# Projections spread three to a step, and the last stage's loads put behind the stores of the next step

## The chip, the cores and the metric

The kernel runs on one core of one Trainium2 chip. The metric is the time of one execution on the device, in microseconds. Three timed runs of the kernel before gave 2846.28, 2846.99 and 2849.72 us; their median is 2846.99 us.

## What is computed

The input x is 8 images of 512 channels by 128 rows by 128 columns, all in float32. Cut to what matters, the reference is:

```python
qkv = einsum('bchw,oc->bohw', x, qkv_w) + qkv_b      # 3 x 64 channels
q, k, v = split(qkv, 3, axis=1)
attn_h = softmax(einsum('bqhw,bkhw->bwqk', q, k))    # one 64x64 matrix for each column w
out_h  = einsum('bwqk,bkhw->bqhw', attn_h, v)
attn_v = softmax(einsum('bqhw,bkhw->bhqk', q, k))    # one 64x64 matrix for each row h
out_v  = einsum('bhqk,bkhw->bqhw', attn_v, v)
out = einsum('bchw,oc->bohw', gamma * (out_h + out_v), out_w) + out_b   # back to 512 channels
return out + x
```

## The kernel before, in words

**An image has two stages.** In the first, 16 *steps* of 8 rows each (ROWS, STEPS) load x, form q, k and v for those rows (`qkv`, line 389), and do the attention of each row. In the second, `middle`, TensorE transposes q and k from rows to columns in 8 passes i of 16 transposes (line 496; VectorE and ScalarE each copy half of them back, lines 782 and 622), and then 8 *turns* do the attention of the columns. S holds the sum of the two attentions.

**The output projection lags one image.** `project` (line 374) multiplies S of the image before by the output weights. It works in *units* of 8 rows; an image has 16 units, and each is cut in four parts o of 128 output channels. One call `project(b, s, o)` is four matrix multiplications of 512 columns. VectorE then adds bias and x to its result, in `add_x2` (line 704), in place, in one of four buffers x2[o], each 128 x 1024 floats (512 KB). Before, units 0 to 11 are projected inside the steps of the next image, units 12 to 15 in its `middle` (unit 12 behind passes 3, 5 and 7 and once more behind the first energies). There is one PSUM place for a projection, so `project` waits for the add before it (line 371).

**Rounds.** The steps go in rounds of four (ROUND). Step 0 of a round carries no projection. Steps 1, 2 and 3 carry a whole unit each: one part o behind each of the step's four pairs p of rows. So a round carries three units (BESIDE).

**The buffers of x.** x is read twice. For q, k and v, ScalarE issues loads of 1 MB each (line 553), two a step, two steps ahead. For the adds, SyncE issues loads of 512 KB (line 212). There is one set of x2, so for each o the order is: the add of unit n, the store of it (line 219), the landing of that store, the load for unit n+1, its landing, the add of unit n+1. SyncE does this for the four o in one program order, with a wait ahead of nearly each instruction: store 0, store 1, load 0, store 2, load 1, store 3, load 2, load 3. A load waits for its store to land (line 211), and whatever stands behind it in the queue waits with it.

**The last stage.** The projections of image 7 have no image to lie beside. They run alone at the end, 16 units, with SETS = 7 sets of x buffers. SyncE's program is then: the loads of units 1 to 6, and for each unit s four stores, followed (while s + 7 < 16) by four loads for unit s + 7 into the set just stored; each of these waits for its own store to land (`load_end`, line 238).

**VectorE in `middle`, before:** copies of passes 0 and 1, then the copy of the last step's row attention (`set_s`, line 724, which waits for line 409 on TensorE, placed behind pass 2), then the copies of passes 2 and on.

Of the kernel before, what the change touches and what calls it, by code (L numbers as in the profile page):

```python
# [15 lines left out]
OC = C // P  # L16
# [23 lines left out]
def axial_attention(nc, x, wqkv_t, qkv_b, wo_t, out_b, gamma, out):  # L40
# [17 lines left out]
    with ExitStack() as ctx:  # L58
# [114 lines left out]
        def opened(engine, *sems):  # L173

            for one in sems:
                engine.sem_inc(one, 1)

        def late_units(i):

            return [(1 + i // 2, 2 * (i % 2) + o) for o in range(2)] if i // 2 + 1 < LATE else []  # L180
# [17 lines left out]
        def _(sp):  # L198
# [33 lines left out]

            def load_end(s):
                for o in range(OC):
                    n = s % SETS
                    if s >= SETS:
                        sp.wait_ge(end_stored[n][o], stores(n, s // SETS))
                    sp.dma_start(x_end[n][o], xo[B - 1, o, :, s * ROWS * W:(s + 1) * ROWS * W])\
                      .then_inc(end_loaded[n][o], 16)

            sp.wait_ge(qkv_done, B * STEPS * PAIRS + 1)
            load_end(1)
            load_end(2)
            sp.wait_ge(eh_done, B * GROUPS + 1)
            for s in range(3, SETS):
                load_end(s)
            for s in range(STEPS):
                for o in range(OC):
                    sp.wait_ge(added, OC * ((B - 1) * STEPS + s) + o + 2)
                    sp.dma_start(yo[B - 1, o, :, s * ROWS * W:(s + 1) * ROWS * W], x_end[s % SETS][o])\  # L250
                      .then_inc(end_stored[s % SETS][o], 16)
                if s + SETS < STEPS:
                    load_end(s + SETS)
            for n in range(SETS):
# [105 lines left out]
        def _(pe):  # L360
# [53 lines left out]
            def step(b, s, lag, beside):  # L414

                t = b * STEPS + s
                for p in range(PAIRS):
                    if later(b) and not lag and p == 1:
                        for k in range(2):
                            pe.wait_ge(s_added[k], b * TURNS + 1)  # L420
                    qkv(b, s, p)
                    if lag and p == 2:
                        exps_t(b, s - 1)
                    if lag and p == 3:
                        apply_rows(b, s - 1)
                    if beside is not None:
                        project(b - 1, beside, p)

# [16 lines left out]
                last.then_inc(ev_done, 1)  # L445

            def round_of_steps(b, r):
                for u in range(ROUND):
                    step(b, r * ROUND + u, u > 0 or later(r), r * BESIDE + u - 1 if u > 0 else None)

# [30 lines left out]
            def middle(b, second):  # L481
# [4 lines left out]
                for i in range(NCG // 4):  # L486
# [41 lines left out]
            def image(b, second):  # L528
                if second:
                    for r in range(STEPS // ROUND):  # L530
                        round_of_steps(b, r)
                else:
                    for s in range(STEPS):
                        step(b, s, s > 0, None)
                middle(b, second)
# [155 lines left out]
        def _(dve):  # L691
# [35 lines left out]
            def step(b, s, lag, beside, kept=None):  # L727

                t = b * STEPS + s
                for p in range(PAIRS):  # L730
# [17 lines left out]
            def round_of_steps(b, r):  # L748
                for u in range(ROUND):
                    s = r * ROUND + u  # L750

                    kept = (b - 1) * KEPT + s - BESIDE if u > BESIDE or later(r) else None
                    step(b, s, u > 0 or later(r), r * BESIDE + u - 1 if u > 0 else None, kept)

# [43 lines left out]
            def middle(b, second):  # L798
                for q in (0, 2):
                    channels(b, 0, q)  # L800
                sums_rows(b, STEPS - 1)
                for q in (0, 2):
                    channels(b, 1, q)
                set_s(b, STEPS - 1, b * KEPT if second else None)
                for o, i0 in enumerate(EARLY_AT):
                    with dve.Fori(i0 - 1, i0 + 1) as i:
                        for q in (0, 2):
                            channels(b, i, q)
                    if second:
                        add_x2(b - 1, EARLY, o)  # L810
                dve.wait_ge(s_set, (b + 1) * STEPS + 1)
# [21 lines left out]
            def image(b, second):  # L833
                if second:
                    dve.wait_ge(oh_done[1], b * TURNS + 1)
                nc.vector.memset(bd, 0.0).then_inc(bd_zero, 1)
                if second:
                    round_of_steps(b, 0)
                    with dve.Fori(1, STEPS // ROUND) as r:
                        round_of_steps(b, r)  # L840
                else:
                    step(b, 0, False, None)
                    with dve.Fori(1, STEPS) as s:
                        step(b, s, True, None)
                middle(b, second)
# [45 lines left out]
```

## Time and profile before

| what | value |
|---|---|
| median of three runs | 2846.99 us |
| the profiled execution's own time | 2847.68 us |
| its span, first to last instruction | 2845.5 us |
| TensorE matmul busy | 2618.0 us, 92% |
| VectorE busy | 1454.9 us, 51% |
| ScalarE busy | 807.8 us, 28% |
| GpSimd busy | 533.4 us, 19% |
| moved by DMA | 809.36 MB, mean 284 GB/s |
| mean granted TensorE clock | 0.975 of full speed |

A busy share is an average over stages. In the profile's 40 slices TensorE is at 8 or 9 tenths everywhere but in the last two slices, where it falls to 6 and 3 tenths while the DMA engines stay at 9 or more; so the last stage has another limit than the rest. Between them the DMA figure swings from 246 GB/s to 332 GB/s within each image.

### The profile page before, as it was taken

The page shows a single profiled execution, that of the slowest core. Times are in us where ns is not written, and L with a number is a line of the kernel's source. Part 1 is how long each engine was busy: PE and PEld are TensorE (multiplying, and loading weights), DVE is VectorE, ACT ScalarE, POOL GpSimd, SP SyncE. Part 2 cuts the span into 40 slices and gives each one's busy share as a digit, 9 for nine tenths or more (in the row PEclk, how much of TensorE's full clock was granted, in tenths as well). Part 3 has the DMA queues.
Part 4 walks back from the last instruction along what each step waited for, and adds up shares of the span by engine and source line. Part 5 has one row for each costly group of instructions (what it writes and reads, how often), then busy time and mean ns, then how long its engine had stood idle before and what let it go on. Part 6 is the DMA issues. An engine that isn't in the chain of part 4 may idle for free.

```text
span 2845.5 us, 60252 instructions
## 1 busy us (share of the span) xinstructions
PE 2618.0 (92%) x21504; PEld 2386.3 (84%) x21504; DVE 1454.9 (51%) x2443; ACT 807.8 (28%) x1921; POOL 533.4 (19%) x609
## 2 busy tenths in 40 slices
PE   8998999999999999999999899999999999999863
PEld 8997999879998899978989789987899979988531
DVE  2226444574445644466444754448444574446752
ACT  1225222342223422243222422225222342223310
POOL 0001121121211211122111211112121221212330
PEclk9999999999999999999999999999999999999986
DMA  6550799879997799987999779997899878996899
GB/s 217 166 162 30 259 326 329 279 246 315 318 327 265 248 323 320 310 274 251 331 322 316 255 258 322 319 310 246 284 326 332 292 246 311 314 321 228 307 380 393
DMA packets 284130, 809.36 MB, mean 284 GB/s; under 512 B 20992, under 2 KB 21632, under 8 KB 283904
## 3 DMA queue, kind: packets, MB, share of 16 engines
q1 hardware_dynamic: 148736, 537.66, 51.9%
q10 hardware_dynamic: 135168, 268.45, 30.6%
q8 instruction: 170, 2.79, 0.4%
q14 instruction: 56, 0.46, 0.0%
HBM read 537.59 MB, written 268.44 MB: 283 GB/s over the span
## 4 chain that ended last, share of the span: by engine, by line
PE 43%; DMA 25%; issue 21%; DVE 6%; POOL 2%; ACT 1%; SPq 1%; POOLq 0%; DVEq 0%; ACTq 0%
PE psum L389 26%; DMA out<-x 17%; PE psum L374 8%; DMA x<-x 6%; DVE x L704 4%; PE psum L409 2%; POOL pr L321 1%; PE psum L443 1%; PE psum L496 1%; DMA out<-QK 1%; POOL s_hl L297 1%; PE psum L477 1%; PE psum L436 1%; DVE S L777 1%; PE psum L399 1%
## 5 line engine op out<-in xcount | busy, mean ns | idle before, releaser
L389 PE MATMUL psum<-wqkv,x 128*128 128x192 f32 x8192 | 1422.8, 329 | 11.1 <-DMA x<-x 9.9
L389 PEld LDWEIGHTS psum<-wqkv,x 128*128 128x128 f32 x8192 | 1350.7, 191 | 42.5 <-issue 11.3
L704 DVE SCALAR_TENSOR_TENSOR x<-psum,bias_o,x 128x1024 f32<-128x1024 f32 x480 | 615.1, 1283 | 309.6 <-DMA x<-x 175.6
L732 DVE TENSOR_TENSOR QK<-psum,bias_qkv 128x256 f32 (+1 forms) x512 | 216.9, 424 | 778.7 <-PE psum L389 778.7
L374 PE MATMUL psum<-s_hl,wo_hi 128*128 128x512 f32 (+1 forms) x1024 | 472.7, 462 | 130.3 <-DVE x L704 101.7
L589 ACT ACTIVATE pt<-psum 128x128 f32<-128x128 f32 x512 | 141.8, 277 | 1218.4 <-DVE QK L732 1217.0
L374 PE MATMUL psum<-s_hl,wo_lo 128*128 128x512 f32 (+1 forms) x1024 | 417.8, 408 | 0.0
L374 PEld LDWEIGHTS psum<-s_hl,wo_hi 128*128 128x128 f32 x1024 | 200.9, 196 | 199.7 <-DVE x L704 126.2
L276 POOL TENSOR_TENSOR pr<-pr,rs 128x256 f32<-128x256 f32 x128 | 78.5, 613 | 1366.4 <-DVE rs L716 1366.4
L297 POOL TENSOR_TENSOR s_hl<-S_late,s_hl (+1 forms) x182 | 231.7, 1273 | 289.3 <-ACT s_hl L567 245.3
L374 PEld LDWEIGHTS psum<-s_hl,wo_lo 128*128 128x128 f32 x1024 | 202.3, 198 | 24.5
L496 PE MATMUL psum<-ident,QK 128*128 128x128 f32 x1024 | 157.3, 311 | 11.6 <-DVE QK L782 11.6
L496 PEld LDWEIGHTS psum<-ident,QK 128*128 128x128 f32 x1024 | 154.0, 258 | 14.5 <-DVE QK L782 13.2
L477 PEld LDWEIGHTS psum<-V,pt 64*64 64x64 f32 x4096 | 134.7, 137 | 36.5 <-issue 25.0
L477 PE MATMUL psum<-V,pt 64*64 64x64 f32 x4096 | 152.6, 224 | 5.7 <-ACT pt L617 5.7
L321 POOL TENSOR_TENSOR pr<-pr,rs 128x256 f32<-128x256 f32 x128 | 78.1, 613 | 386.4 <-DVE rs L772 386.4
L409 PE MATMUL psum<-V,pt 128*128 128x128 f32 x1024 | 139.4, 278 | 0.0
L600 ACT ACTIVATE V<-psum,bias_v 128x512 f32<-128x512 f32 (+1 forms) x128 | 93.2, 728 | 151.2 <-PE psum L436 151.2
L724 DVE COPY S<-psum 128x512 f32 (+1 forms) x128 | 88.5, 691 | 92.9 <-PE psum L409 92.9
L297 POOL TENSOR_TENSOR s_hl<-S,s_hl (+1 forms) x74 | 94.1, 1272 | 216.7 <-ACT s_hl L567 201.4
L409 PEld LDWEIGHTS psum<-V,pt 128*128 128x128 f32 x1024 | 133.8, 189 | 0.0
L567 ACT ACTIVATE s_hl<-S_late (+1 forms) x182 | 114.8, 631 | 50.1 <-PE psum L374 30.5
(40 smaller groups left out, 1743.9 us busy)
## 6 DMA issues: line engine op xcount, KB each, us to landing
x<-x ACTq DMA_DIRECT2D x256, 1024.0 KB, 7.6
x<-x SPq DMA_DIRECT2D x480, 512.0 KB, 6.3
out<-x SPq DMA_DIRECT2D x480, 512.0 KB, 6.9
QK<-x SPq DMA_DIRECT2D x32, 512.0 KB, 9.2
out<-QK SPq DMA_DIRECT2D x32, 512.0 KB, 8.8
wqkv<-wqkv_t SPq DMA_DIRECT2D x1, 384.0 KB, 7.1
V<-wo_t SPq DMA_DIRECT2D x2, 128.0 KB, 8.0
bias_qkv<-qkv_b SPq DMA_DIRECT2D x1, 64.0 KB, 7.0
```

The costliest lines, as they stand in the source:

```text
L297: nc.gpsimd.tensor_tensor(parts[other, :], held[half, bass.ds(at * PAIRS, PAIRS), :] .rearrange("p j w -> p (j w)"), parts[half, :].bitcas ...
L321: nc.gpsimd.tensor_tensor(pr[k][:], pr[k][:], rs[k][:].unsqueeze(2).broadcast_to([P, GPAIRS, D]), ALU.mult).then_inc(h_norm, 1)
L374: last = nc.tensor.matmul(to[:, a, :], w[:, o * P:(o + 1) * P], s_hl[:, bass.ds(t & 1, 1), a, :], start=(k == 0), stop=(k == 1))
L389: last = nc.tensor.matmul(bank[p % 2][:, r * 3 * D:(r + 1) * 3 * D], x1[slot][:, k, at:at + W], wqkv[:, k, :], start=(k == 0), stop=(k == ...
L409: last = nc.tensor.matmul(ov_ps[:, j * W:(j + 1) * W], bd[:, j, :], V[:, bass.ds(s, 1), :, j, :].rearrange("p o w c -> p (o w) c"), start= ...
L477: last = nc.tensor.matmul(oh_bank[k][half, w * D:(w + 1) * D], pt[k][half, at, :], V[half, :, col // 2, :, col % 2], start=True, stop=True)
L496: last = nc.tensor.transpose(ch_bank[q][:, c * P:(c + 1) * P], QK[:, ch // D, :, ch % D], ident[:])
L567: nc.scalar.activation(s_hl[half, bass.ds(t & 1, 1), a, :].rearrange("p o n -> p (o n)"), held[half, bass.ds(at * PAIRS, PAIRS), :] .rearr ...
L589: nc.scalar.activation(v_t[:, 2 * p % PAIRS:2 * p % PAIRS + 2, 2 * p // PAIRS, :], bank[p % 2][:, 0:6 * D].rearrange("p (r d) -> p r d", r ...
L600: nc.scalar.activation(V[:, bass.ds(s, 1), :, :, :].rearrange("p o w j c -> p j (o w) c"), vt_ps[:].rearrange("p (j w c) -> p j w c", j=PA ...
L704: nc.vector.scalar_tensor_tensor(out=x_in, in0=ps.rearrange("p a n -> p (a n)"), scalar=bias_o[:, o:o + 1], in1=x_in, op0=ALU.add, op1=ALU ...
L732: nc.vector.tensor_tensor(QK[:, :, bass.ds(s * ROWS + 2 * p, 2), :], bank[p % 2][:, 0:6 * D].rearrange("p (r q d) -> p q r d", r=2, q=3)[: ...
```

## The change: what it does

It has three parts.

1. **Spreading.** The 48 projections of units 0 to 11 are numbered in order, n = 4 x unit + o. Step s takes numbers 3(s-1) to 3(s-1)+2, behind its pairs p = 0, 1 and 2; step 0 takes none, and the last three (unit 11, o = 1, 2, 3) go behind passes 0, 1 and 2 of `middle`. VectorE's adds follow the same list. So each step from 1 to 15 has three projections, and none has four.
2. **VectorE's `middle`.** The passes are now one loop. `set_s` of the last step stands behind the copies of pass 2 and the add of unit 11's last part, where it stood ahead of the copies of pass 2. This holds for the first image too.
3. **The last stage.** The loads for unit s - 1 + 7 are placed behind the stores of unit s, one load behind each store, where the four loads for unit s + 7 stood behind the four stores of unit s.

VectorE's loops over steps and passes are also written out.

```diff
+        def beside_of(s):
+            return [divmod((s - 1) * BESIDE + n, OC) for n in range(BESIDE)] if s > 0 else []
...
             for s in range(STEPS):
                 for o in range(OC):
                     sp.wait_ge(added, OC * ((B - 1) * STEPS + s) + o + 2)
                     sp.dma_start(yo[B - 1, o, :, s * ROWS * W:(s + 1) * ROWS * W], x_end[s % SETS][o])\
                       .then_inc(end_stored[s % SETS][o], 16)
-                if s + SETS < STEPS:
-                    load_end(s + SETS)
+                    if s > 0 and s - 1 + SETS < STEPS:
+                        load_end(s - 1 + SETS, o)
...
-                    if beside is not None:
-                        project(b - 1, beside, p)
+                    for unit, o in beside[p:p + 1]:
+                        project(b - 1, unit, o)
...
+                    if second and i < BESIDE:
+                        project(b - 1, *beside_of(STEPS)[i])
                     if second and i in EARLY_AT:
                         project(b - 1, EARLY, EARLY_AT.index(i))
...
-                    for r in range(STEPS // ROUND):
-                        round_of_steps(b, r)
+                    for s in range(STEPS):
+                        step(b, s, s > 0, beside_of(s))
...
-                    if beside is not None:
-                        add_x2(b - 1, beside, p)
+                    for unit, o in beside[p:p + 1]:
+                        add_x2(b - 1, unit, o)
...
-                for q in (0, 2):
-                    channels(b, 0, q)
-                sums_rows(b, STEPS - 1)
-                for q in (0, 2):
-                    channels(b, 1, q)
-                set_s(b, STEPS - 1, b * KEPT if second else None)
-                for o, i0 in enumerate(EARLY_AT):
-                    with dve.Fori(i0 - 1, i0 + 1) as i:
-                        for q in (0, 2):
-                            channels(b, i, q)
-                    if second:
-                        add_x2(b - 1, EARLY, o)
+                for i in range(NCG // 4):
+                    for q in (0, 2):
+                        channels(b, i, q)
+                    if i == 0:
+                        sums_rows(b, STEPS - 1)
+                    if second and i < BESIDE:
+                        add_x2(b - 1, *beside_of(STEPS)[i])
+                    if i == 2:
+                        set_s(b, STEPS - 1, b * KEPT if second else None)
+                    if second and i in EARLY_AT:
+                        add_x2(b - 1, EARLY, EARLY_AT.index(i))
```

**TensorE, image 1, the end of step 1 and the start of step 2, before.** `x_3` and `x_0` are the buffers of the 1 MB loads, `s_hl` is S split in two parts, `pt` and `QK` belong to the row attention.

```order
L389 MATMUL psum<-wqkv,x_3 128x192 x8
L409 MATMUL psum<-V,pt 128x128 x4
L374 MATMUL psum<-s_hl,wo_hi 128x512
L374 MATMUL psum<-s_hl,wo_lo 128x512
L374 MATMUL psum<-s_hl,wo_hi 128x512
L374 MATMUL psum<-s_hl,wo_lo 128x512
L436 MATMUL psum<-ident,pt 128x128 x4
L443 MATMUL psum<-QK 64x64 x8
L389 MATMUL psum<-wqkv,x_0 128x192 x8
```

The same place now (the projection's line is 379 in the changed kernel):

```order
L394 MATMUL psum<-wqkv,x_3 128x192 x8
L414 MATMUL psum<-V,pt 128x128 x4
L441 MATMUL psum<-ident,pt 128x128 x4
L448 MATMUL psum<-QK 64x64 x8
L394 MATMUL psum<-wqkv,x_0 128x192 x8
L379 MATMUL psum<-s_hl,wo_hi 128x512
L379 MATMUL psum<-s_hl,wo_lo 128x512
```

The fourth projection of step 1 has gone from behind its last pair to behind the first pair of step 2; each later one moves on in the same way.

**VectorE, `middle` of the images from 1 on, now.** `QK` copies are those of the passes, two a pass; `x_1` to `x_3` are the adds of unit 11, `x_0` the first of unit 12; `S` is `set_s`.

```order
L785 COPY QK<-psum 128x128x4 x2
L717 TENSOR_REDUCE sm<-pr 128x4
L719 RECIPROCAL rs<-sm 128x4
L707 SCALAR_TENSOR_TENSOR x_1<-psum,bias_o,x_1 128x1024
L785 COPY QK<-psum 128x128x4 x2
L707 SCALAR_TENSOR_TENSOR x_2<-psum,bias_o,x_2 128x1024
L785 COPY QK<-psum 128x128x4 x2
L707 SCALAR_TENSOR_TENSOR x_3<-psum,bias_o,x_3 128x1024
L727 COPY S<-psum 128x512
L785 COPY QK<-psum 128x128x4 x2
L707 SCALAR_TENSOR_TENSOR x_0<-psum,bias_o,x_0 128x1024
```

The copy into S has moved from ahead of the third pair of QK copies to behind it, and the three adds of unit 11 are new here.

**SyncE, the start of the last stage's stores, before** (`x2_0` to `x2_3` are set 0, `x1_0` and `x1_1` hold set 1):

```order
L250 DMA out<-x2_3 128x1024
L238 DMA x2_0<-x 128x1024
L238 DMA x2_1<-x 128x1024
L238 DMA x2_2<-x 128x1024
L238 DMA x2_3<-x 128x1024
L250 DMA out<-x1_0 128x1024 x2
L250 DMA out<-x1_1 128x1024 x2
```

and now:

```order
L255 DMA out<-x2_3 128x1024
L255 DMA out<-x1_0 128x1024
L241 DMA x2_0<-x 128x1024
L255 DMA out<-x1_0 128x1024
L241 DMA x2_1<-x 128x1024
L255 DMA out<-x1_1 128x1024
L241 DMA x2_2<-x 128x1024
L255 DMA out<-x1_1 128x1024
L241 DMA x2_3<-x 128x1024
```

A store of the next unit now stands ahead of each load, and four stores lie between a set's store and the load that waits for it.

## Rows read from the trace of the kernel before

**Rows 1.** Windows, eight bare steps, then the steps of images 1, 5, 6. Columns in row one.
```profile
core 0: us, PE busy (x) PEld busy (x) DVE busy (x) ACT busy (x) POOL busy (x), PEclk, DMA share, GB/s
81.89:184.44 102.55, 102.55 (x754) 100.20 (x754) 29.93 (x72) 23.12 (x64) 4.89 (x9) 1.00 0.53 165
...
285.80:547.20 261.40, 251.04 (x1686) 236.47 (x1686) 118.85 (x189) 60.22 (x149) 46.80 (x52) 0.99 0.90 306
...
1653.42:1916.93 263.51, 252.69 (x1687) 237.73 (x1687) 118.92 (x189) 60.29 (x149) 46.80 (x52) 0.99 0.89 305
1996.18:2253.58 257.40, 249.45 (x1688) 234.87 (x1687) 118.89 (x189) 60.28 (x149) 46.82 (x52) 1.00 0.92 314
```

**Rows 2.** Windows, the four steps of one round in image 1.
```profile
298.20:314.70 16.50, 16.50 (x114) 15.50 (x110) 8.46 (x13) 4.15 (x11) 3.15 (x3) 1.00 0.78 247
314.70:331.20 16.50, 16.50 (x114) 15.50 (x110) 8.36 (x14) 4.15 (x11) 3.15 (x3) 1.00 0.91 316
331.20:350.10 18.90, 16.77 (x114) 15.48 (x110) 9.10 (x14) 2.88 (x9) 1.17 (x2) 1.00 0.97 339
350.10:362.90 12.80, 12.80 (x98) 12.52 (x94) 4.08 (x10) 4.09 (x11) 3.70 (x4) 1.00 0.99 348
```

**Rows 3.** Waits, whole span: engine, line, waited for, total us, times, longest.
```profile
DVE x L704 <- DMA x<-x: 175.6, 98, 4.6
...
PE psum L374 <- DVE x L704: 101.7, 79, 4.7
...
PE psum L496 <- DVE QK L782: 11.6, 8, 1.5
```

**Rows 4.** Timeline around the third unit of a round: start, us, engine, work, [idle, releaser].
```profile
338.40 1.28 DVE L704 SCALAR_TENSOR_TENSOR x<-psum,bias_o,x 128x1024 f32<-128x1024 f32 x1 [3.32 <-DMA x<-x]
...
339.74 0.51 PE L374 MATMUL psum<-s_hl,wo_hi 128*128 128x512 f32 x1 [2.13 <-DVE x L704]
```

**Rows 5.** Timeline of SyncE's queue over two units of that round.
```profile
303.64 3.79 SPq L219 DMA_DIRECT2D out<-x  x2
...
324.43 0.96 SPq L219 DMA_DIRECT2D out<-x  x2
332.57 0.36 SPq L212 DMA_DIRECT2D x<-x  x1
333.18 1.03 SPq L219 DMA_DIRECT2D out<-x  x1
...
335.00 0.87 SPq L219 DMA_DIRECT2D out<-x  x1
```

**Rows 6.** DMA, window 298 to 363: issues, KB each, median us to landing.
```profile
x<-x ACTq DMA_DIRECT2D x8, 1024.0 KB, 8.5
out<-x SPq DMA_DIRECT2D x12, 512.0 KB, 7.5
x<-x SPq DMA_DIRECT2D x12, 512.0 KB, 7.1
```

**Rows 7.** Timeline, transposes after the steps of image 1.
```profile
554.56 1.09 PE L409 MATMUL psum<-V,pt 128*128 128x128 f32 x8
...
555.75 0.69 DVE L724 COPY S<-psum 128x512 f32<-128x512 f32 x1 [3.45 <-PE psum L409]
...
557.19 1.00 PE L496 MATMUL psum<-ident,QK 128*128 128x128 f32 x5 [1.54 <-DVE QK L782]
```

**Rows 8.** Windows of the last stage: all, two steps of it, its tail.
```profile
2672.00:2845.50 173.50, 91.33 (x322) 56.91 (x322) 82.23 (x66) 21.39 (x36) 40.84 (x32) 0.76 0.99 384
2734.00:2745.00 11.00, 6.46 (x17) 4.16 (x17) 5.28 (x5) 1.26 (x2) 2.55 (x2) 0.66 1.00 386
2745.00:2756.00 11.00, 6.04 (x16) 3.70 (x16) 4.99 (x4) 1.26 (x2) 2.55 (x2) 0.81 0.99 378
...
2810.00:2842.00 32.00, 0.13 (x1) 0.00 (x0) 1.28 (x1) 0.00 (x0) 0.00 (x0) 0.55 1.03 420
```

**Rows 9.** Windows, a stretch behind a wait of TensorE in image 3.
```profile
1154.40:1157.70 3.30, 3.30 (x12) 3.30 (x11) 1.28 (x1) 0.00 (x0) 0.00 (x0) 0.50 0.93 257
```

More of the change, by code:

```diff
@@ L229, in _, with load_end @@
                 step(b, STEPS - 1, (b + 1, 0))
-            def load_end(s):
-                for o in range(OC):
[L235 to L243, printed above, removed]
+            def load_end(s, o):
+                n = s % SETS
+                if s >= SETS:
+                    sp.wait_ge(end_stored[n][o], stores(n, s // SETS))
+                sp.dma_start(x_end[n][o], xo[B - 1, o, :, s * ROWS * W:(s + 1) * ROWS * W])\
+                  .then_inc(end_loaded[n][o], 16)
+            sp.wait_ge(qkv_done, B * STEPS * PAIRS + 1)
+            for s in range(1, 1 + AHEAD):
+                for o in range(OC):
+                    load_end(s, o)
             sp.wait_ge(eh_done, B * GROUPS + 1)
-            for s in range(3, SETS):
-                load_end(s)
+            for s in range(1 + AHEAD, SETS):
+                for o in range(OC):
+                    load_end(s, o)
             for s in range(STEPS):
@@ L445, in step @@
                 last.then_inc(ev_done, 1)
-            def round_of_steps(b, r):
-                for u in range(ROUND):
-                    step(b, r * ROUND + u, u > 0 or later(r), r * BESIDE + u - 1 if u > 0 else None)
             def energies(b, i, k):
@@ L529, in image @@
                 if second:
-                    for r in range(STEPS // ROUND):
-                        round_of_steps(b, r)
+                    for s in range(STEPS):
+                        step(b, s, s > 0, beside_of(s))
                 else:
                     for s in range(STEPS):
-                        step(b, s, s > 0, None)
+                        step(b, s, s > 0, [])
                 middle(b, second)
@@ L752, in round_of_steps @@
                     kept = (b - 1) * KEPT + s - BESIDE if u > BESIDE or later(r) else None
-                    step(b, s, u > 0 or later(r), r * BESIDE + u - 1 if u > 0 else None, kept)
+                    step(b, s, u > 0 or later(r), beside_of(s), kept)
             def shifted(b, i, k):
@@ L837, in image @@
                 if second:
-                    round_of_steps(b, 0)
-                    with dve.Fori(1, STEPS // ROUND) as r:
+                    for r in range(STEPS // ROUND):
                         round_of_steps(b, r)
                 else:
-                    step(b, 0, False, None)
-                    with dve.Fori(1, STEPS) as s:
-                        step(b, s, True, None)
+                    for s in range(STEPS):
+                        step(b, s, s > 0, [])
                 middle(b, second)
```

## The prediction

> **What bounds the kernel now.** I read the windows by stage first, then the waits, then the timeline of one round. In the stretches of the steps TensorE is busy 250 of 260 us [rows 1]: it sets the pace there. What it could do without waiting comes from image 0, whose steps carry no projection: eight of them take 102.55 us [rows 1], 12.82 each. A step with four projections takes 16.50 when nothing waits [rows 2], so one projection costs (16.50 - 12.82) / 4 = 0.92 us. Sixteen steps with 48 projections should take 205.1 + 44.2 = 249.3 us. The seven stretches (images 1 to 7, from 257.40 to 263.51 [rows 1]) take 1825.6 together, against 7 x 249.3 = 1745. **About 81 us are lost in the steps.**
>
> The round shows where: its third unit's step takes 18.90 instead of 16.50 [rows 2]. VectorE stands 3.32 us before the add of o = 0 for x to land, and TensorE 2.13 us for that add [rows 4]. This comes once in nearly every round, 28 in all. Over the whole span the adds wait 175.6 us for x and TensorE 101.7 us for adds [rows 3], the last stage included. The last stage is different: TensorE is busy 91 of 173.5 us, DMA share 0.99 at 384 GB/s [rows 8].
>
> **Why the third unit waits.** SyncE's program for a unit is a chain. Two consecutive units started their stores at 303.64 and 324.43 [rows 5], though the second one's first add was due a step of 16.5 later, at 320.1: its store stood behind load 3, which waited for store 3. When it is behind, a unit's chain is: store 0 lands, load 0, store 2 (332.57 to 333.18), store 3 (335.00) [rows 5], that lands, load 3, the next store 0. That is two landings plus 0.6, 1.8 and some 1.2, about 4: 2 x 7.5 [rows 6] + 4 = 19. The steps with a unit ask for one every 16.5. So the second unit falls behind and the third stalls; the bare step lets the chain catch up.
>
> **The change, spreading.** The same 48 projections, none added; only three per image (7 x 3 x 0.92 = 19 us of work) move from the steps into `middle`, which costs what it saves. What goes is the burst: without a wait a round is 4 x 12.82 + 12 x 0.92 = 62.3 us, so a unit falls due every 20.8 us, against a chain of 19. I put the adds on a time line (steps of 15.6, the first three pairs 3.6 apart; zero is the end of the first unit's add 0): unit A ends its adds at 0, 3.6, 7.3 and 15.6, B at 19.2, 22.9, 31.2 and 34.8, C at 38.5, 46.8, 50.4 and 54.1, then A again at 62.4. With landings of 7.5 (store) and 7.1 (load) [rows 6]: A's store 3 goes at 15.6, so load 3 at 23.1 and B's store 0 at 23.7 (wanted 19.2); B's load 0 at 31.2 brings x for C at 38.3. C's add 0 would start at 37.2: 1.1 us late. No projection follows it before the next step, and VectorE's next work (the q, k copy of pair 3) comes 2.6 us after the projection, of which the add takes 1.3: 1.3 are free, so this lateness just costs nothing. Every other add has 2 to 6 us to spare by the same reckoning. The wait thus shrinks from 3.3 us to about the edge of zero.
>
> Two bounds. At best all 81 us go. At worst for this mechanism the landings grow, since the load gets even: x1's 8 MB and 24 transfers of 512 KB are 21 MB a round, 336 GB/s at 62.3 us. The fullest steps of today reach 339 and 348 at shares of 0.97 and 0.99 [rows 2], and the row at 316 has 0.91. So the DMA engines would be at about 97%, and landings scatter. With each landing 1 us longer C would be late by 4 and a round keeps 2 to 3 us, that is, nothing is gained. I take between: 0.9 us kept per round, 25 us in all, nearer the good end because the landings of rows 6 were already taken at these shares. Gain 55, ends 0 and 81. A part of it is clock: behind a wait of 3.3 us in image 3 the granted clock was 0.50 for a stretch of 3.3 us [rows 9], its lower level of 1.2 GHz, which cost half of it; these stretches are in the 81.
>
> Queues: the split of S (ScalarE, GpSimd) stays in its steps, and every projection that moves moves later, so s_hl is ready earlier relative to it. ScalarE's split of a round's third unit waits for the last projection of its first, now behind pair 0 of the same step, ahead of the pair after which ScalarE splits: free. In `middle` ScalarE's split of unit 13 now waits for unit 11's last part, some 2 us, with its copies of pass 3 behind it; TensorE needs those only at pass 4, 4 us on: free. The written-out loops of VectorE, 51% busy, I cost at 0, within 5 either way.
>
> **VectorE's `middle`.** In all eight images TensorE stands 1.5 us before pass 3, since the QK copies of pass 2 stand behind the copy into S, which waits for line 409 [rows 7]. That copy is now behind them. 11.6 us [rows 3] go. What could be late next: the three new adds, 1.28 us each. Pass i is 2.4 us of transposes plus 0.9 of projection, and VectorE's work in it 2 x 0.69 + 1.28 + at most 0.69 = 3.35. It fits just; with the 1.1 us of line 409 pass 2 has more. Gain 11, ends 5 and 12.
>
> **The last stage.** Today it moves 378 to 386 GB/s where loads and stores alternate by fours (11.0 us a unit of 4.19 MB), while the tail of stores alone runs at 420 [rows 8]. The loads of units 7 to 15 and as many stores are 9 x 4.19 = 37.7 MB: 99 us at 382, 90 at 420. If the dip comes from few transfers in flight around the switch, it goes: -9. If it comes from reads and writes mixing, it stays or, with every load now between two stores, grows: I bound it by the same size, +9. The share is 1.00 through the dips, which speaks for the second. I take -3.
> By the Trainium skill ("DMA: Bandwidth & Descriptors", section Bandwidth) transfers between HBM and SBUF are bound at about 358 GB/s by the HBM side; by that rule this term would be 0 and the sum 3 us higher. The trace does not bear it out: its tail ran at 420 [rows 8]. The HBM Reference of the skill (section Specifications) gives about 425 for a core that streams alone, and the 420 agree.
>
> **Sum.** 2847.7 (the profiled execution, 0.7 above the median) - 55 - 11 - 3 = 2778.7; on the median's footing 2778.
>
> **Rivals.** (1) *The DMA engines are full, the wait only moves.* For it: shares of 0.94 and up, above. Against: the bare step runs at 0.99 with the same landings. Then the steps gain 0 to 20, the rest 14: 2822, from 2813 to 2833. (2) *Slower: SyncE's chain becomes the pace of the whole round.* The bare step no longer lets it catch up, so once two landings plus 4 exceed 20.8 us, every unit is late and the delay never drains; it costs more than today's round (65.2, that is 21.7 a unit) once a store takes over 8.9 us to land. At 9.3 the chain is 22.6, the round 67.8: +2.6 x 28 = 73, less 14: 2906. For it: single 1 MB loads already take 8.5 [rows 6]. Against: 7.5 is today's median in the crowded steps. (3) *It doesn't do what it says*: TensorE waits at another place, as behind pass 3, for VectorE held up by C's add; then about half of the 55 is gained, 2805, inside my range.
>
> **How the numbers follow.** Forecast (with 3 in its range) 0.74, its own range 2755 to 2810; rival 1 0.18; rival 2 0.05; 0.03 for no visible change by sums that cancel. The range 2752 to 2824 reaches into rival 1. About 0.2% (5.7 us) is what a measurement of this kernel tells from none: faster 0.92, same 0.03, slower 0.05.
>
> **What would show it.** Right: steps of 15.6 us without the 18.9; the stretch of an image's steps near 250 us; DMA share there about 0.95 and even; adds' wait for x in the steps below 1 us each, mostly at C's add 0; no idle before pass 3; eight transfers of the last stage in under 11 us. Wrong: store landings above 8.9 us, SyncE never idle on adds in the steps, or last-stage windows below 378 GB/s.

## The result, and the profile after

The changed kernel takes 2735.28 us (median of four runs, 2734.86 to 2740.31) against 2846.64 for the kernel before: a ratio of 0.961, with a 95% interval from 0.960 to 0.963. It is 111 us faster. The forecast was 2778 with a range from 2752; the direction was right, the size was short by 43 us, and the time lies below the range. The range was also narrower than its own terms: their best ends, 81, 12 and 9 us, give 2745. The profiled execution took 2735.39 us, its span is 2732.9.

First the windows of the steps in the changed kernel, one row for each of images 1, 5 and 7, and below them one whole step with three projections and two whole rounds. The columns are those of [rows 1].

```profile
core 0: us, PE busy (x) PEld busy (x) DVE busy (x) ACT busy (x) POOL busy (x), PEclk, DMA share, GB/s
284.60:530.80 246.20, 245.59 (x1677) 233.40 (x1675) 116.73 (x186) 60.23 (x149) 46.86 (x52) 1.00 0.92 317
...
1591.20:1837.40 246.20, 245.59 (x1678) 233.39 (x1674) 116.74 (x186) 60.17 (x149) 46.87 (x52) 1.00 0.93 319
...
2243.70:2489.90 246.20, 245.59 (x1678) 233.38 (x1675) 116.71 (x186) 59.97 (x149) 46.88 (x52) 1.00 0.90 310
312.60:328.20 15.60, 15.60 (x110) 14.79 (x106) 7.59 (x12) 4.18 (x11) 3.15 (x3) 1.00 0.93 315
312.00:374.30 62.30, 62.30 (x425) 59.20 (x424) 30.28 (x49) 15.40 (x38) 11.73 (x13) 1.00 0.95 326
374.30:436.60 62.30, 62.30 (x426) 59.20 (x424) 30.36 (x49) 15.39 (x38) 12.29 (x14) 1.00 0.98 340
```

These rows show that TensorE has nothing left to wait for. An image's steps take 246.1 or 246.2 us in every image; three projections have gone to `middle` (2.8 us), so this answers to 249.0, against the 249.3 that the prediction called unwaited and the 257 to 264 of [rows 1]. TensorE is busy in all of a round's 62.3 us. The DMA share of 0.95 to 0.98 in these rounds is what the prediction expected, without the harm it expected from it.

The waits of the changed kernel, over the whole span, answer to [rows 3]:

```profile
DVE x L707 <- PE psum L379: 183.9, 249, 6.9
...
PE psum L379 <- DVE x L707: 30.6, 62, 2.5
DVE x L707 <- DMA x<-x: 28.6, 26, 2.2
```

The adds' wait for x has gone from 175.6 to 28.6 us, TensorE's for the adds from 101.7 to 30.6, and what VectorE waits for now is the projection. In the steps of images 1 to 7 only 2.7 us of waiting for x are left, at three adds, and TensorE waits for no add there; the rest lies in the turns and the last stage. There is no row any more for a transpose (line 497 here) waiting on a QK copy.

The landings, in a window of two rounds of the changed kernel (issues, KB, median us from issue to landing), and then the same window, 350 to 474, of the kernel before:

```profile
x<-x ACTq DMA_DIRECT2D x16, 1024.0 KB, 8.3
x<-x SPq DMA_DIRECT2D x24, 512.0 KB, 6.2
out<-x SPq DMA_DIRECT2D x24, 512.0 KB, 6.4
```

```profile
x<-x ACTq DMA_DIRECT2D x15, 1024.0 KB, 7.9
x<-x SPq DMA_DIRECT2D x24, 512.0 KB, 7.0
out<-x SPq DMA_DIRECT2D x24, 512.0 KB, 7.5
```

SyncE's transfers, which lie on the chain, land sooner than before (6.2 and 6.4 against 7.0 and 7.5), and the 1 MB loads, which are issued two steps ahead, land later (8.3 against 7.9). The window flatters the change a little: over all steps of images 1 to 7 the medians are 6.4 (loads) and 6.6 (stores) against 7.0 and 7.4, and 8.2 against 7.7 for the 1 MB loads.

The last stage: the whole of it, two stretches where loads and stores alternate, in the changed kernel, against [rows 8].

```profile
2570.50:2732.90 162.40, 96.43 (x256) 55.24 (x256) 81.65 (x65) 20.14 (x32) 40.87 (x32) 0.71 1.00 404
2630.00:2641.00 11.00, 7.84 (x18) 4.46 (x18) 5.57 (x5) 2.52 (x4) 3.05 (x3) 0.66 1.03 420
2641.00:2652.00 11.00, 7.95 (x19) 4.81 (x18) 5.51 (x5) 1.26 (x2) 2.67 (x3) 0.66 1.03 419
```

The dips to 378 are gone. The stage starts at 371 GB/s in its first 20 us (362 before), and then runs at 412 to 420 until the last transfers are out; its mean is 404 against 384.

**Where the 112.6 us of span went.** I took the stages from the first and last instruction of each in both traces. Moved work is the three projections an image that have gone from the steps to behind the passes, 7 x 3 x 0.92 = 19.3 us.

| stage | before | after | difference |
|---|---|---|---|
| steps of images 1 to 7 | 1825.8 | 1723.1 | -102.7, of which 19.3 is moved work |
| transposes of images 1 to 7 | 165.8 | 172.2 | +6.4, with 19.3 of moved work |
| the same of image 0 | 21.7 | 20.0 | -1.7 |
| turns of images 1 to 7 | 397.7 | 390.5 | -7.2 |
| from the last turn to the end | 170.7 | 162.3 | -8.4 |
| the rest of image 0 | | | +1 |

So the steps gave 83 us, the transposes 15 (19.3 - 6.4 + 1.7) and the last stage 8. The 7 of the turns are no gain of the change as far as these traces tell: three kernels below (the new last stage alone, the halved loads, and load 3 moved) have the turns' work as it was and take 386 to 390 us for them as well. So 397.7 is the long one; the mean granted clock in its turns is 0.961, in those of the changed kernel 0.982.

### The profile page after: what moved, and what is told of

It reads as the page before. It is cut to its first block, busy times and chain, and to the rows that moved or that the text cites. A ratio compares the mean times of both kernels' runs of the same rounds, so it can differ in the third digit from the quotient of the medians.

```text
span 2732.9 us, 58696 instructions
## 1 busy us (share of the span) xinstructions
PE 2595.8 (95%) x21504; PEld 2376.6 (87%) x21504; DVE 1463.1 (54%) x2443; ACT 809.4 (30%) x1921; POOL 534.4 (20%) x609
## 4 chain that ended last, share of the span: by engine, by line
PE 69%; issue 19%; DMA 4%; DVE 3%; POOL 2%; ACT 1%; POOLq 0%; SPq 0%; DVEq 0%; ACTq 0%
PE psum L394 43%; PE psum L379 12%; PE psum L414 4%; PE psum L448 3%; DMA out<-x 3%; PE psum L497 2%; PE psum L441 2%; POOL pr L326 1%; DMA out<-QK 1%; POOL s_hl L302 1%; DVE x L707 1%; PE psum L478 1%; PE psum L404 1%; DVE S L780 1%; DMA x<-x 1%
## 5 line engine op out<-in xcount | busy, mean ns | idle before, releaser
L735 DVE TENSOR_TENSOR QK<-psum,bias_qkv 128x256 f32<-128x256 f32 x512 | 217.3, 424 | 769.0 <-PE psum L394 769.0
L379 PE MATMUL psum<-s_hl,wo_hi 128*128 128x512 f32 (+1 forms) x1024 | 474.5, 463 | 53.3 <-DVE x L707 30.6
L727 DVE COPY S<-psum 128x512 f32<-128x512 f32 x128 | 88.5, 692 | 69.4 <-PE psum L414 69.4
## 6 DMA issues: line engine op xcount, KB each, us to landing
out<-QK SPq DMA_DIRECT2D x32, 512.0 KB, 12.1
```

What stands on the lines that cost most here:

```text
L379: last = nc.tensor.matmul(to[:, a, :], w[:, o * P:(o + 1) * P], s_hl[:, bass.ds(t & 1, 1), a, :], start=(k == 0), stop=(k == 1))
L735: nc.vector.tensor_tensor(QK[:, :, bass.ds(s * ROWS + 2 * p, 2), :], bank[p % 2][:, 0:6 * D].rearrange("p (r q d) -> p q r d", r=2, q=3)[: ...
```

## The parts by themselves

The first four kernels each make one part of the change in the kernel before.

**Spreading alone.** The changed kernel with both other parts undone; VectorE's loops stay written out. SyncE's last stage is put back as it was, and in `middle`:

```diff
                 for i in range(NCG // 4):
+                    if i == 2:
+                        set_s(b, STEPS - 1, b * KEPT if second else None)
                     for q in (0, 2):
                         channels(b, i, q)
...
-                    if i == 2:
-                        set_s(b, STEPS - 1, b * KEPT if second else None)
```

> The kernel before with the spreading alone (three projections a step, the last three in middle); the copy into S stays ahead of pass 2's copies and the last stage keeps its old order. VectorE's step and pass loops are written out, as in the changed kernel. Theory (the burst of units was all the loss in the steps): the steps of images 1 to 7 fall from about 261 to 246 us each, so 83 us go, plus a few us in the turns: 2756 to 2764. Rival (the parts need each other, a wait in middle eats some of it): over 2775. Rival (the written-out loops bring part of it): this run is as good, but e4_loops is faster too.

It took 2755.62 us, 90 less than the 2846.05 of the kernel before (ratio 0.967, interval 0.965 to 0.970). Its steps take 246.1 to 247.3 us an image. The first theory holds. What it did not foresee is in the transposes: the three projections that went there are 19.3 us of work over seven images, and the transposes grew by 12.7. They partly fill the wait before pass 3, which was 11.6 us in [rows 3] and is here:

```profile
PE psum L496 <- DVE QK L784: 5.1, 8, 1.4
```

**The copy alone.**

```diff
+                for q in (0, 2):
+                    channels(b, 2, q)
                 set_s(b, STEPS - 1, b * KEPT if second else None)
                 for o, i0 in enumerate(EARLY_AT):
-                    with dve.Fori(i0 - 1, i0 + 1) as i:
+                    with dve.Fori(i0 - 1 if o else i0, i0 + 1) as i:
```

> The kernel before, with only the copy of the last step's row attention into S moved behind the QK copies of pass 2. Theory: the 1.45 to 1.54 us before pass 3 go in all eight images, with 0.3 us of restart each: 12 to 15 us, 2832 to 2835. Rival (the time comes back at the next wait, before pass 4 or the energies): 0 to 5 us, above 2841.

It took 2827.87, ratio 0.994 (0.991 to 0.997): 18 us less, 9 to 26 by the interval. The transposes take 21.9 us an image (22.9 in one) instead of 23.7: 13 us over eight images by the trace. The other 5 us are inside the scatter of this kernel's runs (2820.52 to 2843.52).

**The last stage alone.** SyncE's new order of it in the kernel before, as in the diff of the change.

> The kernel before with only the new order of SyncE's last stage. Theory (few transfers in flight made the dips): 8 us, 2838 to 2840, and windows of 11 us there at 415 GB/s or more. Rival (the gain comes only with the rest of the change, because the stage starts in another state): under 3 us.

It took 2837.11, ratio 0.996 (0.994 to 0.999): 9 us. Windows of its last stage:

```profile
2668.00:2831.70 163.70, 96.83 (x256) 56.28 (x256) 81.61 (x65) 20.18 (x32) 40.95 (x32) 0.70 1.00 403
2732.00:2743.00 11.00, 8.18 (x20) 4.65 (x18) 5.74 (x5) 1.26 (x2) 3.17 (x3) 0.66 1.03 420
```

420 GB/s again, so this part does not need the others.

**VectorE's loops written out, nothing moved.**

```diff
-                    with dve.Fori(1, STEPS // ROUND) as r:
+                    for r in range(1, STEPS // ROUND):
                         round_of_steps(b, r)
```

(and the same for the steps of image 0 and the passes.)

> The kernel before with VectorE's loops over rounds, steps and passes written out and nothing moved. Theory: no change, within 3 us of before. Rival (the branches and register work of VectorE held the adds up, and their going is the part of the gain that my sum lacks): 10 us or more faster.

It took 2841.82, ratio 0.998 (0.996 to 0.999): about 6 us by the ratio, 4 by the medians. That is more than the 3 us I allowed and less than the rival's 10. The 90 us of the spreading alone contain what the loops give. The adds' wait for x in it is 177.5 us, as before, so the loops have nothing to do with the main effect; whether the few us are VectorE's branches or the scatter (2832.26 to 2846.36) I can't say.

90, 18 and 9 make 117, against 111 measured together. The parts don't need each other, but the first two overlap: beside the spreading the copy's place gives 8 us by the traces (the transposes of images 1 to 7 take 178.5 us with the spreading alone and 172.2 with both, and those of image 0 fall by 1.7), where alone it gives 13, since the moved projections had already filled part of the wait.

## Why the third unit waited

The prediction named two things at once: the burst of units, and SyncE's order, which makes a store stand behind a load that waits. It also feared a third, full DMA engines. Five kernels take them apart.

**Less DMA load, bursts and order as before.** In the kernel before, half of the channel blocks of x are not loaded for q, k and v from image 1 on, so that its result is not the reference's:

```diff
-                act.dma_start(x1[slot][:], xk[b, :, :, ...])
+                n = KT if isinstance(b, int) and b == 0 else KT // 2
+                act.dma_start(x1[slot][:, 0:n, :], xk[b, :, 0:n, ...])
```

> The kernel before, with the 1 MB loads of x for q, k and v halved in bytes from image 1 on (two of four channel blocks are loaded; the result is then not the reference's). Theory (landings, stretched by the load of x for q, k and v, make the chain 19 us): the store and load landings fall to 5 us or less, the chain to 14, below the 16.5 of a step, and the third unit's wait goes: steps near 249 us, 2757 to 2767. Rival (the chain is made of SyncE's own order and issue times, not of DMA load): the 18.9 us step stays, less than 20 us gained.

2763.01 us, 84 less than the 2846.71 of the kernel before. The window of image 1's steps, and the landings in 298 to 363, against [rows 6]:

```profile
285.80:534.80 249.00, 248.39 (x1689) 234.99 (x1687) 119.36 (x189) 60.28 (x149) 46.82 (x52) 1.00 0.76 257
```

```profile
out<-x SPq DMA_DIRECT2D x12, 512.0 KB, 4.3
x<-x SPq DMA_DIRECT2D x12, 512.0 KB, 4.8
x<-x ACTq DMA_DIRECT2D x8, 512.0 KB, 5.2
```

With landings of 4.3 and 4.8 the chain of a unit is some 13 us instead of 19, the bursts ask for one every 16.5, and the steps take 249.0 us (249.8 in one image). So landing times feed the wait, and the unwaited time of the steps is as reckoned.

**Four projections and two, by turns.** In the changed kernel; 46 projections stay in the steps where it has 45, and two go behind the passes where it has three:

```diff
+            first, count = (s - 1) * BESIDE + (s - 1) % 2, 4 if s % 2 else 2
+            return [divmod(first + n, OC) for n in range(count)]
```

> The changed kernel with four projections in odd steps and two in even ones (one more left than 45 for the steps: 46; two in middle). The mean per step is the same three. Theory (a unit must fall due no faster than SyncE's chain of about 19 us): two steps take 16.5 + 14.7 = 31.2 us for a unit and a half, still 20.8 a unit, and never a second full unit 16.5 us behind the first, so no wait comes back: within 5 us of the changed kernel, 2730 to 2740. Rival (the four-projection step itself is what costs, by its fuller DMA load in a short time): a good half of the wait comes back, 2775 or more.

2787.27 us: 52 come back, as the rival said, and my number fell. Of the 83 us that the steps had gained, 49 are lost again. The trace shows the place, the add of part 0 of a round's second unit; it waits in 20 of the 21 second, third and fourth rounds of the seven images. Its timeline in image 1:

```profile
382.50 1.28 DVE L710 SCALAR_TENSOR_TENSOR x<-psum,bias_o,x 128x1024 f32<-128x1024 f32 x1 [3.37 <-DMA x<-x]
...
383.84 0.50 PE L382 MATMUL psum<-s_hl,wo_hi 128*128 128x512 f32 x1 [2.19 <-DVE x L710]
```

I had looked at the mean time of a unit, 20.8 us, where the shortest distance between two adds of the same part counts. With four and two, a round's first unit fills a step of 16.5 us and its second starts right behind it: 16.5 us, the same as in the old bursts. With three a step the shortest distance is 19.2. The wait is that of [rows 4]: 3.4 and 2.2 us. The rival's reason, a step too full for the DMA engines, is tested two kernels below.

**The order, made worse.** In the changed kernel, per unit four stores and then four loads:

```diff
-                    if o > 0:
-                        load(*following, o - 1, t + 1)
-                load(*following, OC - 1, t + 1)
+                for o in range(OC):
+                    load(*following, o, t + 1)
```

> The changed kernel with SyncE's order per unit in the steps turned to four stores and then four loads. Same bytes, same pace of projections. Theory (the chain in SyncE's order sets how early x comes): load 0 is issued only behind the store of part 3, 15.6 us after part 0's add, lands 6.4 us later, past the 17.9 us at which the next unit wants it: about 24 us a unit against 20.8, so up to 3 x 28 = 90 us slower than the changed kernel, 2790 to 2830, with adds waiting for x in each unit. Rival (only the evenness of the DMA load mattered): within 5 us of the changed kernel.

3086.98 us, slower than even the kernel before by 8.5% (ratio 1.085, 1.080 to 1.089), and slower than the changed kernel by 352, far more than my 90. Not one byte or projection is different. The adds' wait for x in the steps of image 1 (283.3 to 563.2; total, times, longest), the window of these steps, and a piece of SyncE's queue:

```profile
DVE x L706 <- DMA x<-x: 39.7, 8, 7.3
...
283.30:563.20 279.90, 257.18 (x1677) 242.10 (x1675) 115.63 (x186) 60.50 (x149) 46.84 (x52) 0.96 0.82 283
...
301.20 15.84 SPq L223 DMA_DIRECT2D out<-x  x4
317.41 3.31 SPq L216 DMA_DIRECT2D x<-x  x4
323.51 14.74 SPq L223 DMA_DIRECT2D out<-x  x4
```

The four stores are spread over 16 us, because each waits for its add, and load 0 stands behind the last of them (317.41, with its own store gone at 301.20). Then x is not there when the next unit begins. The steps grow to 272 to 280 us an image, 217 us over the seven. That alone is more than my 90, and the reason is a slip in the sum: the 3 us were a unit's, and I took them 28 times, once a round, where there are 84 units in these steps. I had also missed what the order does to `middle` and the turns, where units follow each other faster: 29.7 to 31.5 us of transposes instead of 24.6, and 68.5 to 70.2 of turns instead of 54 to 58, 41 and 96 us in all. TensorE's clock fell with it: these steps have a granted clock of 0.96, where the changed kernel has 1.00, so parts of them ran at the lower of its two levels.

**The order, made better.** The kernel before, bursts and all, with one load moved: load 3 behind the next unit's store 0.

```diff
-                    if o > 0:
+                    if o == 0:
+                        load(b, s, OC - 1, t)
+                    else:
                         load(*following, o - 1, t + 1)
-                load(*following, OC - 1, t + 1)
...
```

> The kernel before with one load moved in SyncE's order: load 3 of a unit stands behind the next unit's store 0 instead of ahead of it. The projections stay in bursts of four a step, the bytes are the same. Theory (in the burst the third unit waits because store 0 of the second stands 4.3 us behind load 3): store 0 goes at once, x for the third unit lands about 334 on the page's time instead of 338.4, inside the 335.1 at which it is wanted; of the 83 us lost in the steps 50 to 80 go: 2767 to 2797. Rival (two landings of 7.5 and 7 us back to back are too long for steps of 16.5, or the DMA engines are simply full in the burst): the wait stays at 2 us or moves to another part, under 25 us gained, above 2820.

2764.84 us, ratio 0.972 (0.969 to 0.974): 80 us gained by the place of one load, 77 of them in the steps. This is the sharpest of the runs. The windows of image 1's steps, then the four steps of the round that [rows 2] shows:

```profile
286.00:535.70 249.70, 248.80 (x1690) 235.01 (x1686) 118.37 (x188) 60.13 (x149) 46.88 (x52) 1.00 0.91 323
298.50:315.00 16.50, 16.50 (x114) 15.50 (x110) 8.46 (x13) 4.15 (x11) 3.15 (x3) 1.00 0.81 253
315.00:331.50 16.50, 16.50 (x114) 15.51 (x110) 7.92 (x13) 4.14 (x11) 3.15 (x3) 1.00 0.98 354
331.50:348.00 16.50, 16.21 (x100) 15.03 (x96) 8.70 (x13) 2.33 (x8) 1.17 (x2) 1.00 0.98 353
348.00:361.00 13.00, 13.00 (x102) 12.70 (x103) 4.61 (x10) 4.23 (x11) 3.70 (x4) 1.00 1.02 369
```

The third unit's step takes 16.5 instead of 18.9, in a burst that is denser than before: 353 and 369 GB/s where the kernel before had 339 and 348. So the DMA engines could carry more than they did there, whatever the share of 0.99 said. SyncE's queue shows why, beside [rows 5]:

```profile
303.93 0.37 SPq L219 DMA_DIRECT2D out<-x  x1
304.59 0.36 SPq L212 DMA_DIRECT2D x<-x  x1
...
320.43 0.35 SPq L219 DMA_DIRECT2D out<-x  x1
323.43 0.34 SPq L212 DMA_DIRECT2D x<-x  x1
```

The second unit's store 0 goes at 320.43, 16.5 after the first one's, where it went at 324.43 before; load 3 follows at 323.43, when store 3 has landed, as early as it ever did. The stores' median landing here is 8.1 us, longer than the 7.5 of [rows 6], and still TensorE hardly waits: 2.2 us for adds in the steps of images 1 to 7, against 63.3 before. VectorE's adds go on waiting for x (129.5 us in these steps against 151.1), but not so long that TensorE has to. So it is the 4 us behind load 3 that made TensorE's wait, not the landings alone.

**All but the spreading.** The kernel before with the diff just shown, that of the copy alone, and the new order of the last stage.

> The kernel before with load 3 behind the next unit's store 0, the copy into S behind pass 2, and the new order of the last stage: all of the change but the spreading, which the moved load replaces. Theory (the spreading gained only by letting SyncE's chain keep up, which the moved load does as well): 2764.8 less 18 and 9 us of the two other parts, 2735 to 2742, the same as the changed kernel within 0.3%. Rival (even DMA load is worth something of its own, beyond the order): 2750 or more.

2739.64 us (2731.76 to 2740.93). The changed kernel had 2735.28, measured at another time. The kernel before had 2840.01 beside this one and 2846.64 beside that, so the ratios are 0.964 (0.961 to 0.967) and 0.961 (0.960 to 0.963). The spreading can be replaced nearly whole by the moved load. By the traces a little stays: its steps take 249.0 to 251.8 us an image where the spread ones take 246.2 + 2.8 = 249.0, 6 us over the seven images, and its adds still wait 158.7 us for x in total, though TensorE waits for them no longer than in the changed kernel (30.5 against 30.6 us). The spreading buys slack more than time.

## In flight in the last stage

**Loads by fours, but behind the next unit's stores** (changed kernel):

```diff
-                    if s > 0 and s - 1 + SETS < STEPS:
-                        load_end(s - 1 + SETS, o)
+                if s > 0 and s - 1 + SETS < STEPS:
+                    for o in range(OC):
+                        load_end(s - 1 + SETS, o)
```

> The changed kernel with the last stage's loads grouped: four stores of unit s, then four loads for unit s + 6. Theory (in flight): each load still waits for a store issued four stores ago, long landed, so up to eight transfers are in flight and the dips stay away: as the changed kernel, within 2 us. Rival (the switch from loads to stores in one group makes the dips, whatever is in flight): 6 to 9 us slower than the changed kernel, with windows of 380 GB/s.

**One by one, but close behind their own store** (changed kernel); each load now waits for the store two places ahead of it in the queue:

```diff
-                    if s > 0 and s - 1 + SETS < STEPS:
-                        load_end(s - 1 + SETS, o)
+                    if o and s + SETS < STEPS:
+                        load_end(s + SETS, o - 1)
+                if s + SETS < STEPS:
+                    load_end(s + SETS, OC - 1)
```

> The changed kernel with the last stage's loads one store behind, within the same unit (store o, then load o - 1 of unit s + 7). Theory (in flight): each load waits for the landing of a store issued just ahead, so only one to three transfers are in flight, and the stage runs well below 380 GB/s for the nine units that are loaded there: 20 to 60 us slower than the changed kernel. Rival (alternating loads and stores is what keeps the rate up, whatever is in flight): as the changed kernel, within 3 us.

2739.00 and 2780.97 us. One window of the stage in each, first by fours, then one by one:

```profile
2641.00:2652.00 11.00, 6.53 (x16) 4.47 (x16) 5.11 (x4) 1.26 (x2) 2.71 (x3) 0.69 1.03 418
```

```profile
2650.00:2661.00 11.00, 7.55 (x15) 4.62 (x16) 4.52 (x4) 1.26 (x2) 2.53 (x2) 0.50 0.83 276
```

Groups of four reach 414 to 418 GB/s once they stand behind the next unit's stores, and alternation falls to 270 to 276 when each load waits for a store hardly ahead of it. I counted the transfers of SyncE's queue in flight, from issue to landing, in windows of 11 us of each kernel:

| kernel | in flight, mean (least to most) | GB/s |
|---|---|---|
| one by one, close behind their store | 3 (2 to 4) | 270 to 276 |
| before: by fours, close behind their stores | 4.9 (3 to 7) | 374 to 386 |
| changed: one by one, four stores back | 9.3 (8 to 10) | 419 to 420 |
| by fours, behind the next unit's stores | 12.1 (11 to 14) | 414 to 418 |

The rate follows the number in flight up to 9, and not the way in which reads and writes are mixed: either order stands both near the top and below it. From 9 to 12 nothing more comes, only the landings grow, from 11 to 12 us to 15. The 3.7 us by which the groups of four are slower lie within their runs' scatter (2733.78 to 2741.77), though their last stage is longer by as much, 166.0 us against 162.4.

## A version that beats both

In the last stage nothing but 124 transfers of 512 KB matters, and eight of the loads have their buffers free earlier, since the 1 MB buffers are idle once the last step's q, k and v are made.

```diff
...
-            for s in range(1, 1 + AHEAD):
-                for o in range(OC):
-                    load_end(s, o)
+            for n in range(LATE):
+                s = EARLY + n
+                step(B - 2, s, (B - 2, s + 1) if n + 1 < LATE else (B - 1, 0))
+                if n < 2 * AHEAD:
+                    for o in (0, 1):
+                        load_end(1 + n // 2, 2 * (n % 2) + o)
             sp.wait_ge(eh_done, B * GROUPS + 1)
```

The first kernel has this edit alone; the second and third, which are the same, have load 3 moved behind the next store 0 as well.

> The changed kernel with the eight loads of x for units 1 and 2 of the last stage issued in the turns of image 7 (their buffers are free once q, k and v of the last step are made), two behind each of the late units. Theory (the last stage is 124 transfers at 1.25 us each and nothing else): 8 transfers fewer in it, 8 to 10 us faster than the changed kernel, 2725 to 2728. Rival (they hold up the stores and loads of the late units in the turns, or the stage then waits for TensorE's first unit): under 4 us.

> The changed kernel with both: load 3 behind the next unit's store 0, and the early loads of the last stage. Theory: the steps have no wait left to lose, so only the turns of image 7 and the others' few x waits can gain from the order: 2722 to 2728. Rival (the later load 3 makes a new wait in the turns, where units follow each other every 13 us): slower than e9_early_end by 5 us or more.

> The kernel with the spreading, the moved load 3 and the early loads of the last stage again, beside the one without spreading on the same chip. Theory: 2722 to 2730; at least 5 us below the kernel without spreading, since there the burst still leaves some wait in the steps (249.0 to 250.9 us against 249.0). Rival: no difference beyond the early loads' own 9 us in the last stage.

The early loads alone gave nothing: 2738.20 us. The rival, that they hold up the late units, was right. The windows of image 7's turns and of the last stage:

```profile
2521.70:2583.10 61.40, 51.52 (x856) 39.89 (x855) 47.72 (x95) 28.02 (x69) 14.88 (x20) 0.94 0.83 278
2583.10:2740.70 157.60, 93.11 (x256) 54.30 (x256) 81.33 (x65) 20.14 (x32) 40.87 (x32) 0.73 1.00 404
```

The stage is 4.8 us shorter than in the changed kernel (162.4), and the turns ahead of it 5.4 longer (61.4 against 56.0): the early loads stand in SyncE's queue among the late units' own, and TensorE waits 3.9 us for one of the late units' adds. With load 3 moved as well (the second kernel), the same two windows are:

```profile
2509.70:2569.90 60.20, 51.14 (x856) 39.70 (x855) 47.69 (x95) 28.07 (x69) 14.93 (x20) 0.94 0.91 310
2569.90:2722.80 152.90, 89.10 (x256) 52.14 (x256) 81.23 (x65) 20.16 (x32) 41.04 (x32) 0.75 1.00 405
```

The stage is now 9.5 us shorter, the turns 4.2 longer, and the turns of the other images are at the lower end of their scatter (54.4 to 56.0). It took 2726.25 and, measured again at another time, 2726.28 us: 9 us under the changed kernel and 13 under the kernel without spreading that ran beside it (2739.64), ratio to the kernel before 0.959 (0.957 to 0.960) and 0.960 (0.958 to 0.963).

## Point by point

- **What bounds the kernel, the loss in the steps (81 us):** right. 83 came back, and with the load halved the steps took 249.0 us by trace, against the reckoned 249.3.
- **Why the third unit waits:** right in its mechanism, shown by the run with load 3 moved. I should have asked there already what the order costs by itself.
- **The sum's main term, 55 of 81:** here the prediction failed, and this is 28 of the 43 us that it was short by. I kept 0.9 us a round, 25 us in all, because at 97% the landings would scatter and grow. The share came, 0.95 to 0.98 in the rounds, the growth did not: over the steps SyncE's stores land in 6.6 us instead of 7.4 and its loads in 6.4 instead of 7.0, and nothing was kept, so the term is 83. Two readings led to it. I took the 339 and 348 GB/s at a share of 0.97 to 0.99 for the engines' limit, where the same stretch later carried 353 and 369. And I took the landings of the bursts for those of an even issue. The run with load 3 moved keeps the bursts, and its medians stay at 7.4 and 6.8; so it is the spreading that shortened them.
- **That C's add would be late by 1.1 us at landings of 7.5 and 7.1:** not seen; with 6.4 and 6.2 the same reckoning has it on time. The three short waits for x that are left in the steps, 0.8 to 1.0 us each, are at add 0 of unit B and not of C.
- **The copy into S, 11 us:** mis-sized by a little. Alone it gave 13 us by the trace, since an image's transposes lost 1.8 us where the bare wait was 1.5, and that wait was the bound of 12. Together with the spreading the transposes gave 15, of which the copy's place is 8.
- **That the three projections moved to `middle` cost what they save:** wrong, to the good. They are 19.3 us of work and cost 12.7, because they stand partly in the wait before pass 3. The wait was counted whole for the copy and not at all for them, and the two terms share it.
- **The last stage, 3 between -9 and +9:** mis-sized, 8.4; the first of the two causes named, few transfers in flight, is the right one. The sign I used against it, a share of 1.00 through the dips, says nothing of whether more in flight would help.
- **Splits and queues at no cost:** right; TensorE has no wait at these places.
- **Missing from the sum:** 7 us in the turns. Three kernels that leave the turns' work as it was have them too, so by these traces they belong to the scatter of the kernel before, whose granted clock was lower there, and not to the change. Why it was lower there is open.
- **The miss in all:** 28 in the steps, 4 in the transposes, 5 in the last stage and 7 in the turns, less 1 in image 0, are the 43 us.
- **Rivals:** the full DMA engines were ruled out by the denser burst at 353 and 369 GB/s. The chain as the pace of the whole round did not come, though the run with the stores first shows that SyncE's order can set that pace, at 3087 us. The third, TensorE waiting behind pass 3 instead, did not come either: no transpose waits for a copy any more.

## What to carry to other kernels

When one queue issues loads that wait for stores, look at what each waiting load holds up behind it: here a single load, put one place later, gave 80 us by itself, where the whole change gave 111. Compare the shortest distance between two uses of a buffer, not the mean one, with its chain of landings. When two parts of a change feed on the same wait, as the copy's place and the moved projections do here, count the wait once. Before an engine or DMA share near 1.00 is taken for a limit, look whether another stretch of the same trace moves more bytes at the same share.

## What I had not expected of the hardware

- The share of busy DMA engines did not tell how full they were. It read 0.99 to 1.00 at 348, 378, 384 and 404 GB/s, and 1.03 at 420.
- Half-megabyte transfers on one queue ran at 270 to 276 GB/s when a load waited for the store two places ahead of it, at 374 to 386 with groups of four against their own stores, and at 414 to 420 behind the next unit's stores.
- With the same bytes in a round, an even issue shortened the landings of 512 KB transfers from 7.0 and 7.4 us to 6.4 and 6.6, medians over the steps of images 1 to 7, and lengthened those of the 1 MB loads on the other queue from 7.7 to 8.2.
